# A new opening for an attention and expert layer: norms on two engines, negated-identity products for the first maxima

**Profiler page.** One profiled execution on the slowest core, in us unless ns is written; L12 is line 12 of the kernel. 1 busy time (PEld: TensorE's weight loads), 2 busy tenths in 40 slices (PEclk: granted clock), 3 DMA queues, 4 the chain that ended last, 5 costly groups with the idle time before them and its releaser, 6 DMA issues.

```text
span 253.8 us, 6168 instructions; the slowest of 8 cores (249.7 to 253.8 us)
## 1 busy us (share of the span) xinstructions
PE 230.3 (91%) x2414; PEld 120.9 (48%) x2414; DVE 192.4 (76%) x362; ACT 147.5 (58%) x253; POOL 171.8 (68%) x172
## 2 busy tenths in 40 slices
PE   8387876999999999999999999999999997889793
PEld 2121323555565655555554556565555674434230
DVE  3368694689888887888887898879799457669695
ACT  2543553667686757666575756676565765248330
POOL 1604157496987878796969978786777982475472
PEclk9777999899999999999999999999999999999999
DMA  6322464634352534433232415242332000000011
GB/s 113 97 62 62 103 178 144 155 90 85 84 106 75 115 77 100 97 86 82 45 79 51 99 30 114 45 92 54 75 83 46 3 0 4 0 3 0 0 41 41
DMA packets 19195, 17.88 MB, mean 70 GB/s; under 512 B 3424, under 2 KB 17376, under 8 KB 19168
## 3 DMA queue, kind: packets, MB, share of 16 engines
q1 hardware_dynamic: 18880, 17.48, 30.2%
q10 hardware_dynamic: 288, 0.02, 0.1%
HBM read 4.35 MB, written 0.52 MB: 19 GB/s over the span
## 4 chain that ended last, share of the span: by engine, by line
PE 66%; DVE 13%; SPq 9%; issue 3%; DMA 3%; ACT 3%; POOL 1%; DVEq 0%; ACTq 0%
PE ps_s L908 9%; PE ps_s L902 9%; SPq L218 8%; PE ps_z L777 6%; PE ps_o L801 5%; PE ps_o L802 5%; PE ps_o L803 5%; PE ps_m L737 5%; PE ps_m L741 3%; PE ps_m L738 3%; PE ps_m L809 3%; DVE a L685 3%; DMA y_tok<-y 2%; DVE mx L538 1%; DMA stack<-mrow 1%
## 5 line engine op out<-in xcount | busy, mean ns | idle before, releaser
L301 POOL TENSOR_TENSOR p_lo<-p 128x512 bf16<-128x512 f32 x126 | 128.9, 1041 | 42.0 <-ACT p L393 41.7
L393 ACT ACTIVATE p<-ps_s 128x512 f32<-128x512 f32 x128 | 76.2, 596 | 40.9 <-PE ps_s L908 38.6
L528 DVE TENSOR_REDUCE mx<-ps_z 128x2 f32<-128x1024 f32 x60 | 73.4, 1223 | 21.3 <-PE ps_z L777 21.0
L801 PE MATMUL ps_o<-vt,p 128*128 128x65 bf16 x512 | 60.4, 194 | 0.2 <-DVE o_sb L554 0.2
L802 PE MATMUL ps_o<-vt,p 128*128 128x64 bf16 x512 | 60.4, 195 | 0.0
L803 PE MATMUL ps_o<-vt,p_lo 128*128 128x65 bf16 x512 | 60.0, 193 | 0.0
L801 PEld LDWEIGHTS ps_o<-vt,p 128*128 128x128 bf16 x512 | 48.7, 98 | 14.6 <-issue 1.6
L802 PEld LDWEIGHTS ps_o<-vt,p 128*128 128x128 bf16 x512 | 48.3, 98 | 12.7 <-issue 0.6
L908 PE MATMUL ps_s<-stack 65*128 65x512 bf16 x128 | 49.0, 383 | 2.9 <-DMA stack<-mrow 2.9
L902 PE MATMUL ps_s<-stack 128*128 128x512 bf16 x128 | 48.9, 382 | 0.0
L803 PEld LDWEIGHTS ps_o<-vt,p_lo 128*128 128x128 bf16 x512 | 48.3, 100 | 0.0
(11 more groups left out here) (153 smaller groups left out, 356.4 us busy)
## 6 DMA issues: line engine op xcount, KB each, us to landing
stack<-h_stage SPq DMA_DIRECT2D x32, 128.0 KB, 2.4
stack<-l_stage SPq DMA_DIRECT2D x64, 64.0 KB, 2.0
stack<-h_stage SPq DMA_DIRECT2D x64, 64.0 KB, 2.0
w<-w SPq DMA_DIRECT2D x12, 256.0 KB, 3.0
y_tok<-y SPq DMA_DIRECT2D x2, 256.0 KB, 4.3
x1T<-yT SPq DMA_DIRECT2D x1, 512.0 KB, 3.7
outT<-o_st SPq DMA_DIRECT2D x4, 128.0 KB, 1.8
stack<-mrow SPq DMA_DIRECT2D x15, 2.0 KB
```

Source lines behind the costliest of these rows:

```text
L301: nc.gpsimd.tensor_tensor(p_lo[:, h, kc, :], p32[:, h, kc, :], p_hi(h, kc), ALU.subtract).then_inc(S["plo_ok"], 1)
L393: act.activation(p32[:, h, kc, :], ps_s[:, s % 2, :], ACT.Exp, scale=SCALE).then_inc(S["exp_ok"], 1)
L528: nc.vector.tensor_reduce(mx[:, x % 2, :, t], ps_z[:, :, :], AX.X, ALU.max).then_inc(S["max_ok"], 1)
L801: mm(d, ph, vh, start=(kc == 0 and t == 0), stop=False, skip_group_check=True)
```

**Old kernel.**

| what | value |
|---|---|
| time, median of 3 runs | 255.33 us (254.79 to 256.58) |
| time of the profiled execution | 255.91 us |
| its span, slowest core (4) | 253.8 us |
| spans of the eight cores | 249.7 to 253.8 us |
| PE busy | 230.3 us, 91% |
| DVE busy | 192.4 us, 76% |
| POOL busy | 171.8 us, 68% |
| ACT busy | 147.5 us, 58% |
| chain that ended last | PE 66%, DVE 13%, SyncE's queue 9% |

**Task.**

```python
x = x + attention(layernorm(x), Wq, bq, Wk, bk, Wv, bv, Wo, bo)
x = x + experts(layernorm(x), shared_up, shared_down, routed_up, routed_down, router_w)

# attention
att = softmax(einsum('bhqd,bhkd->bhqk', q, k) / sqrt(64))
out = einsum('bhqk,bhkd->bhqd', att, v).reshape(b, n, H * D_V) @ Wo.T + bo
# experts
shared = einsum('tse,she->th', gelu(einsum('th,seh->tse', xt, shared_up)), shared_down)
gate = top4(softmax(xt @ router_w.T))
routed = einsum('tre,rhe->th', gelu(einsum('th,reh->tre', xt, routed_up)) * gate, routed_down)
```

**Change tried.** The first sequence's tokens are loaded in two halves, on two queues. ScalarE normalises tiles 0 and 1, VectorE tiles 2 and 3, and TensorE turns each on its own semaphore. Pair 0's row of maxima is set to zero, and the maxima are subtracted by four more matmuls in each block of scores: the maxima in bf16, broadcast over 128 columns, times a negated identity. That takes the place of turning them, negating them and the two DMAs `mrow0`. ScalarE writes pair 1's projections as float32 into `gl`, and GpSimd makes both halves. ScalarE's queue issues two of pair 0's DMAs and the row of pair 1. The tables of pair 0 are new, one step of maxima moves from pair 0 to pair 1, GpSimd's memset of the ones stands ahead of the norm, six groups of weights are loaded at the start (four before), and the warming matmuls go from 14 and 3 to 20 and none. Unchanged lines and the list of semaphore names are cut here.

```diff
--- before.py
+++ after.py
@@ -22,8 +22,7 @@
...
 TOP = 4
 DH = 64
-WARM = 14
-WARM_AGAIN = 3
+WARM = 20
...
@@ -34,15 +33,17 @@
...
               ln_lo=0, diff=0, bias=0, gate_lo=2)
-PE_FIRST = dict(turn_first=1, proj_k=2, proj_q=6, proj_v=10, turn_max=18)
-ACT_FIRST = dict(hi_k=1, w_hi=7, hi_q=3, v_hi=8)
-DVE_FIRST = dict(lo_k=2, lo_q=7, v=7, row=11)
-FIRST_MAX_AT = {0: (1, 0), 1: (1, 1), 2: (1, 2), 3: (1, 3), 5: (2, 0), 6: (2, 1)}
-PE_FIRST_V = {4: 1, 6: 2, 9: 3}
-ACT_FIRST_V = {2: 1, 4: 2, 6: 3}
-DVE_FIRST_V = {2: 1, 4: 2, 6: 3}
+PE_FIRST = dict(proj_k=17, proj_q=20, proj_v=24, turn_max=18)
+ACT_FIRST = dict(hi_k=11, w_hi=9, hi_q=14, v_hi=15)
+DVE_FIRST = dict(lo_k=12, lo_q=14, v=15, row=11)
+FIRST_MAX_AT = {2: (1, 0), 3: (1, 1), 4: (1, 2), 5: (1, 3), 7: (2, 0)}
+SECOND_MAX_AT = {0: (1, 1), 1: (1, 2), 3: (1, 3), 5: (2, 0), 7: (2, 1)}
+PE_FIRST_V = {9: 2, 10: 3}
+ACT_FIRST_V = {2: 1, 6: 2, 8: 3}
+DVE_FIRST_V = {2: 1, 6: 2, 8: 3}
+POOL_FIRST_W_LO = 1
...
@@ -135,8 +136,8 @@
-        mx0 = sb("mx0", [P, 2, NB], F32)
-        mrow0 = sb("mrow0", [NB, 2, P], BF16)
+        mx0 = sb("mx0", [P, 2, NB], BF16)
+        neg = sb("neg", [P, P], BF16)
...
@@ -184,8 +184,21 @@
...
             return (ps_m[:, 0, :], ps_m[:, 1, :], ps_o[:, 0, :], ps_o[:, 1, :])[kc] if g == 0 else ps_m[:, 1, :]
+        def row_place(x):
+            return stack[DH:DH + 1, x % 4, QB0:QB1 + 1, :].rearrange("o h (t q) -> o (h t) q", q=P)
+        def stack_place(x, kind, which, h):
+            stage = (h_stage if kind == "hi" else l_stage)[:, x % 2, which, :]
+            src = stage[h * DH:(h + 1) * DH].unsqueeze(1)
+            if which == 0:
+                places = [(0, (KA0, KB1)[h], 2)] if kind == "hi" else [(DH, (KA0, KA1)[h], 1)]
+            else:
+                places = [(0, QA0 + h, 1), (DH, QA0 + h, 1)] if kind == "hi" else [(0, QB0 + h, 1)]
+            return [(stack[row:row + DH, x % 4, col:col + n, :], src.broadcast_to([DH, n, N])) for row, col, n in places]
         def max_steps(x):
-            return {s: (x + dx, t) for s, (dx, t) in (FIRST_MAX_AT if x == 0 else MAX_AT).items() if x + dx < X}
+            return {s: (x + dx, t) for s, (dx, t) in ({0: FIRST_MAX_AT, 1: SECOND_MAX_AT}.get(x, MAX_AT)).items() if x + dx < X}
...
@@ -198,46 +211,32 @@
...
                 sp.dma_start(y_tok[:, b, :, :], y[b].rearrange("(t p) d -> p t d", p=P)).then_inc(y_in[b], 16)
-            load_y(0)
-            for k in range(EARLY):
+            sp.dma_start(y_tok[:, 0, 0:2, :], y[0, 0:2 * P, :].rearrange("(t p) d -> p t d", p=P)).then_inc(y_in[0], 16)
+            for k in range(EARLY + 2):
                 load_w(k)
...
                 for kind, which in parts:
                     sp.wait_ge(S[f"{kind}_ok"], 2 * x + which + 1)
-                    stage = (h_stage if kind == "hi" else l_stage)[:, x % 2, which, :]
                     for h in heads:
-                        src = stage[h * DH:(h + 1) * DH].unsqueeze(1)
-                        if which == 0:
-                            places = [(0, (KA0, KB1)[h], 2)] if kind == "hi" else [(DH, (KA0, KA1)[h], 1)]
-                        else:
-                            places = [(0, QA0 + h, 1), (DH, QA0 + h, 1)] if kind == "hi" else [(0, QB0 + h, 1)]
-                        for row, col, n in places:
-                            sp.dma_start(stack[row:row + DH, x % 4, col:col + n, :],
-                                         src.broadcast_to([DH, n, N])).then_inc(stacked[x % 2][h], 16)
+                        for dst, src in stack_place(x, kind, which, h):
+                            sp.dma_start(dst, src).then_inc(stacked[x % 2][h], 16)
...
             def max_row(x):
                 sp.wait_ge(S["mrow_ok"], x)
-                dst = stack[DH:DH + 1, x % 4, QB0:QB1 + 1, :].rearrange("o h (t q) -> o (h t) q", q=P)
-                sp.dma_start(dst, mrow[:, :]).then_inc(S["mrow_in"], 16)
-            for h in range(2):
-                stack_in(0, PARTS, (h,))
-                sp.wait_ge(S["mrow0_ok"], h + 1)
-                dst = stack[DH:DH + 1, 0, QB0 + h, :].rearrange("o (t q) -> o t q", q=P)
-                sp.dma_start(dst, mrow0[:, h, :]).then_inc(mrow0_in[h], 16)
+                sp.dma_start(row_place(x), mrow[:, :]).then_inc(S["mrow_in"], 16)
+            stack_in(0, (("hi", 0), ("lo", 0), ("lo", 1)), (0,))
+            stack_in(0, PARTS, (1,))
             stack_in(1, PARTS, (0, 1))
-            for k in (EARLY, EARLY + 1):
-                load_w(k)
             for x in range(X):
                 if x + 2 < X:
                     stack_in(x + 2, PARTS, (0, 1))
-                if x + 1 < X:
+                if 0 < x < X - 1:
                     max_row(x + 1)
...
@@ -262,6 +261,10 @@
...
+            pool.wait_ge(S["ident"], 2)
+            nc.gpsimd.memset(stack[DH:DH + 1, 1:4, KB0:KB1 + 1, :], 1.0).then_inc(S["ones_pool"], 1)
+            pool.wait_ge(S["ones_pool"], 1)
             def rstd_of(n):
...
@@ -269,8 +272,6 @@
...
             pool.wait_ge(S["rstd_ok"], 1)
-            nc.gpsimd.memset(stack[DH:DH + 1, 1:4, KB0:KB1 + 1, :], 1.0).then_inc(S["ones_ok"], 1)
-            pool.wait_ge(S["ones_ok"], 2)
             nc.gpsimd.memset(vt[:, :, :, :, DH:DH + 1], 1.0)
...
@@ -281,8 +282,15 @@
...
                                         ALU.subtract).then_inc(S["w_lo_pool"], 1)
-            for k in range(2, EARLY):
-                pool_weights_lo(k)
+            pool_weights_lo(2)
+            for which in range(2):
+                pool.wait_ge(S["first32"], which + 1)
+                nc.gpsimd.tensor_copy(h_stage[:, 1, which, :], gl[:, which, :]).then_inc(S["hi_ok"], 1)
+                pool.wait_ge(S["hi_ok"], 2 + which + 1)
+                pool.wait_ge(S["lo_ok"], 2 + which)
+                nc.gpsimd.tensor_tensor(l_stage[:, 1, which, :], gl[:, which, :], h_stage[:, 1, which, :],
+                                        ALU.subtract).then_inc(S["lo_ok"], 1)
             def make_selection():
...
@@ -300,6 +308,8 @@
...
                     nc.gpsimd.tensor_tensor(p_lo[:, h, kc, :], p32[:, h, kc, :], p_hi(h, kc),
                                             ALU.subtract).then_inc(S["plo_ok"], 1)
+                    if x == 0 and s == POOL_FIRST_W_LO:
+                        pool_weights_lo(EARLY - 1)
                     if s == POOL_W_LO and EARLY + x < len(groups):
...
@@ -316,6 +326,7 @@
...
         @block.scalar
         def _(act):
+            act.dma_start(y_tok[:, 0, 2:4, :], y[0, 2 * P:4 * P, :].rearrange("(t p) d -> p t d", p=P)).then_inc(y_in[0], 16)
             act.dma_start(b_col[:, :], b_cols).then_inc(S["b_in"], 16)
...
@@ -362,22 +373,39 @@
...
                 ins.then_inc(S["xn_ok"], 1)
+            def first_norm():
+                act.wait_ge(S["shift_ok"], 1)
+                for t in range(2):
+                    act.activation(xn[:, t, :], y_tok[:, 0, t, :], ACT.Identity, scale=ln[:, 2, t:t + 1],
+                                   bias=ln[:, 3, t:t + 1]).then_inc(S[("xn_first", "xn_ok")[t]], 1)
+            def first_stack():
+                act.wait_ge(S["hi_ok"], 2)
+                for dst, src in stack_place(0, "hi", 1, 0):
+                    act.dma_start(dst, src).then_inc(stacked[0][0], 16)
+            def second_pair(which):
+                act.wait_ge(S["proj"], 2 + which + 1)
+                col = 1 + (PAIRS if which == 0 else 0)
+                act.activation(gl[:, which, :], proj_bank(1, which), ACT.Identity, bias=b_col[:, col:col + 1]).then_inc(S["first32"], 1)
             weights_hi(0)
-            ln_norm(0, y_tok[:, 0, :, :])
+            first_norm()
+            xT_hi(0)
             weights_hi(1)
-            xT_hi(0)
+            weights_hi(2)
             act.wait_ge(S["b_in"], 16)
             hi_part(0, 0)
             hi_part(0, 1)
-            hi_part(1, 0)
-            hi_part(1, 1)
+            first_stack()
+            second_pair(0)
+            second_pair(1)
+            weights_hi(3)
             act.activation(bv_hi[:, :], b_col[:, 2 * PAIRS:3 * PAIRS], ACT.Copy).then_inc(S["bv_ok"], 1)
...
             act.wait_ge(S["pinit"], 1)
             v_hi(0, 0)
-            weights_hi(2)
-            weights_hi(3)
...
@@ -398,6 +426,8 @@
...
                         if x > 0:
                             act.wait_ge(S["smax"], x * NB)
+                        else:
+                            act.wait_ge(S["hi_ok"], 4)
                         hi_part(x + 2, 0)
...
@@ -407,6 +437,9 @@
...
                     if at == place["w_hi"] and EARLY + x < len(groups):
                         weights_hi(EARLY + x)
+                    if x == 0 and at == 13:
+                        act.wait_ge(S["mrow_ok"], 1)
+                        act.dma_start(row_place(1), mrow[:, :]).then_inc(S["mrow_in"], 16)
                     if at == place["o_hi"] and x > 0:
...
@@ -537,10 +570,6 @@
...
```

(89 more changed lines are left out.)

**Predicted.** The prediction took TensorE as full from about 42 us, with a chain of latencies ahead of pair 1's first score product. That product 6.8 us earlier, less 0.4 us, was summed as 6.5 us less: 248.8 us, range 245.8 to 252.6 us.

**Effect.** Faster: a run takes 2.9% less time than it did.

| | before | after |
|---|---|---|
| time, median of the undisturbed runs | 255.1 us (four runs) | 247.68 us (247.02, 247.68, 249.2) |
| time of the profiled execution | 255.91 us | 247.02 us |
| its span, slowest core | 253.8 us | 244.7 us |

The ratio is 0.9709, 95% interval 0.9637 to 0.9782. A fourth run of the new kernel, at 272.38 us, had a lower granted clock on one whole die; it is left out of the ratio. The page of the new kernel: span, busy times, slices, and the chain that ended last by engine.

The account below looks back on a forecast made before the run.

Parts of the forecast that it names:

- pair 1 was to start 6.8 us earlier: TensorE's first score product of pair 1, at 42.28 us in the old kernel, was to come at 35.5 us.
- Norms, 0.8 us: Ahead of pair 0: four ScalarE norm tiles took 1.65 us; two beside two on VectorE should give back 0.8 us.
- The first exponential 4 us earlier: Start of pair 0: products replace turn, negation and DMA; with the norm's 0.8 us, from 23.64 to near 19.5 us.
- VectorE sets the length of pair 0 afterwards: In pair 0, VectorE's maxima and evictions make 14 to 15 us, putting pair 1's first product at 33 us at best.
- two to three us of slack: Before pair 1: allowance for imperfect order and the row's landing, moving its first product from 33 us to 35.5 us.
- the 18.5 us assumed: In pair 0: forecast end of head 0's maxima, from which VectorE's 14 to 15 us were counted.
- The time moves by what pair 1's start moves by, less 0.4 us: After pair 1's start TensorE is full, so its 6.8 us carry through, less 0.4 us for maxima moved into pair 1.
- The way to a slower kernel: In pair 0: GpSimd or ScalarE holds up the exponentials, TensorE idles and clocks down; about 259 us; slower by over 1% 0.06.

**Why the forecast time came true although its account of the gain did not.**

The time was forecast at 248.8 us and measured at 247.68 us. Behind it two errors went opposite ways: pair 1 was to start 6.8 us earlier and started 9.8 us earlier (medians of the cores), and 0.4 us of that were to be lost again where 2.4 us were. That they nearly cancel is luck. The sum itself is 0.1 us off, as 6.8 less 0.4 is 6.4 and not 6.5.

**Main cause.** About half of the gain in time goes with SyncE's queue, and it is the largest part that a run singles out. SyncE issues DMAs in order, at 0.6 to 0.7 us each, and holds a transfer, with all behind it, until its data are ready. In the old kernel it waited in this way 2.9 and 0.7 us for two rows of maxima, 2 KB for pair 0 in all. The 22 transfers behind the second took 14.9 us, and the row of pair 1 behind these was issued 1.9 us after it was ready (median of the cores), for which TensorE waited 0.5 to 2.4 us. Three runs show the price. With only those two rows moved to ScalarE's queue in the old kernel, the ratio is 0.9847 (0.9771 to 0.9922), with pair 1 starting 2.4 us earlier, of which up to 0.9 us is scatter ahead of pair 0. With the rows replaced by products it is 0.9817 (0.9776 to 0.9857), and pair 1 starts 2.7 us earlier; the intervals overlap, so nothing shows that the products are better than a row on another queue. With only pair 1's row put back on SyncE's queue, behind pair 2's ten transfers, the new kernel goes from a ratio of 0.97 to 0.9859 and pair 1 starts 5.1 us later; the clock that falls to 0.83 to 0.91 after TensorE's wait is part of this. These prices don't add, as each run leaves another order around the queue.

The other half is not split. With the two rows on ScalarE's queue the old kernel had pair 1's row ready at 36.2 us, the new kernel at 26.2 us. These ten us go with the earlier first exponential and with the new order of pair 0, and no run moved that order by itself. With all of them in place and pair 1's row on SyncE's queue the gain is 1.4%.

The page "DMA: Bandwidth & Descriptors" of the Trainium skill, in the section "Issuing engines are not separate DMA queues", says that issuing on several engines saves only the time on the sequencer, "which is usually small relative to the DMA itself". Here it is not small: 0.65 us for each transfer that lands about 2 us after its issue, and 14.9 us for 22 of them, besides the waits.

**Norms, 0.8 us, by two tiles on each of two engines.** The step was a little too small. From the start of the statistics to ScalarE's read of the turned tiles the old kernel takes 5.6 us and the new one 4.6 us, 1.0 us less, by the two engines and by turning each tile as it is ready; how those two share it was not tried. Another 0.6 us are there when the statistics start, with the tokens loaded in two halves on two queues; the halved load was left out of the sum. Of these 0.6 us up to 0.4 us can be scatter, as the variants of the old kernel with the old load start up to 0.4 us earlier than it.

**The clock.** No term stood for it. The old kernel's granted clock was 0.50 to 0.70 between 10 and 15 us (0.50 is 1.2 GHz), after TensorE had been idle for 1.3 to 3.8 us ahead of the turned tiles, and at 0.50 a 512-column product started every 0.43 us. In the new kernel the idle time is 0.7 us or less and the clock stays at 2.4 GHz, with a start every 0.22 us. The page "TensorE: Matmul & The Clock Gate" of the Trainium skill gives 426.7 and 215.7 ns for these starts in its section "Wait — 56ns, not 53.3ns?"; the trace agrees. From turned tiles to the first maximum this is 1.6 us (5.64 against 4.07 us, medians of the cores). Keeping the clock with ten more warming matmuls made the old kernel 0.5% faster (ratio 0.9946, 0.9906 to 0.9985). In the new kernel the six extra ones are not what keeps it: with 14 the clock was 1.00 too and the ratio 0.968.

**The first exponential 4 us earlier, because products take the place of turn, negation and landing.** The step failed. It came 5.7 us earlier in the median of the cores, but with the products alone in the old kernel it did not come earlier (22.6 against 21.85 us). The latency of turn and row was hidden: TensorE, which takes its work in order, filled the gap of 4.3 us between the maxima and the exponential without a pause, with three V products, three warming matmuls and two products of head 1 ahead of the scores; the warming matmuls alone take 1.3 us of it at the lower clock. In the new kernel these stand elsewhere or are gone, and the gap is 0.95 us (15.49 to 16.44 us). That the new order closes it is read from the traces; no run changed the order alone.

**VectorE sets the length of pair 0 afterwards, 14 to 15 us from the end of head 0's maxima, and two to three us of slack.** The first half held. From the end of those maxima (15.49 us) to the product that reads pair 1's row (30.61 us) it took 15.1 us. With two more evictions on VectorE, and none of that work on GpSimd, pair 1 started 2.1 us later. The slack was not needed, and the start was 3 us earlier than the 18.5 us assumed. So that product came at 30.61 us and not at 35.5 us. The prediction called the one it started from, at 42.28 us, pair 1's first score product; it is the second, and it belongs to the latest of the old kernel's cores (39.4 to 42.3 us).

**The time moves by what pair 1's start moves by, less 0.4 us.** This step missed on its side too. Pair 1's first exponential moved by 9.8 us in the medians, the end of the span by 8.4 us, and the time of the slowest core by 7.4 us. Between pair 2 and pair 8 0.8 us were lost, and by pair 15 1.3 us, in steps of up to 0.4 us for a pair. Core 6 lost another 1.6 us behind the last exponential (45.6 us, where the seven others took 44.0 or 44.1). Its last VectorE instruction comes as soon behind that exponential as on core 5, to 0.01 us; then SyncE's queue takes 2.49 us to issue the last two stores, where core 5's takes 0.81 us. What makes the small steps of the middle was not settled.

The way to a slower kernel, GpSimd or ScalarE holding up the exponentials, did not come about. GpSimd had both halves of pair 1 ready at 17.73 us, while SyncE was still issuing the pair's first transfers.

**What to carry to other kernels.**

Read the DMA-issuing queue like an engine: list what it issues in order, and look for a small transfer whose wait holds up many others, or which stands behind many others. Moving one to another engine's queue costs a few lines, and paid as much here, within the intervals, as the arithmetic that avoids it. Before a chain of latencies is given the price of a gap, list what the engine that ends the gap has in its order there: TensorE had no pause in it. Sum a change from medians over all cores and not from the slowest core alone; and when a wait ends at a late DMA, ask when that DMA was issued before counting its latency.

**What the hardware showed that was not expected.**

A transfer of 64 or of 128 KB from one SBUF tile to another took SyncE's queue 0.5 to 0.7 us to issue, for both sizes alike. Four in a row took 2.51 us in one place of the old kernel and 3.43 us in another, with one of the four at 1.51 us and no wait that the profile shows; what held that one stays open. The two last stores of the new kernel, 128 KB each, took 0.81 us to issue on core 5 and 2.49 us on core 6, and made core 6 the slowest. Subtracting a maximum by four 128-column products in a block costs TensorE 0.23 us, measured from the start of the first to the start of what follows (16.18 to 16.41 us on core 6 of the new kernel).
